# First two full attentions computed by key columns instead of by query rows

### Which function is being tuned?

```python
q, k, v = heads(x @ Wq), heads(x @ Wk), heads(x @ Wv)      # 16 heads of 8, 1024 rows
scores = einsum('bhqd,bhkd->bhqk', q, k) / sqrt(8)
scores = scores + bias(distance)                           # layer 0
scores = where(causal, scores, -inf)                       # layer 1
out = einsum('bhqk,bhkd->bhqd', softmax(scores), v) @ Wo
x = layernorm(x + out)
```

### Which lines change?

Both layers' attention goes from `attention_phase` to a new `column_attention_phase`, and `heads_finish_phase` to `turned_finish_phase`. Scores are computed twice. A "unit" is one head and 128 queries: TensorE makes the row of scores and VectorE finds its least value, and nothing else is done with the row. A "step" is four heads, 512 queries and 128 keys: TensorE makes the same scores with keys on the partitions, with the row's least value as two more operand rows (50 rows in all), ScalarE takes the exponential from PSUM into SBUF, and TensorE multiplies it by v with the four heads in four groups of 32 output rows, with a column of ones beside v for the sum. Layer 0 has 128 units and 64 steps, layer 1 has 128 units and 48 steps. Where the distance bias is not constant, 256 queries for each key tile, it is added by three bfloat16 matmuls with the identity; elsewhere it is a constant of the exponential's instruction, so an exponential may be in two parts. In layer 0 there are 27 such bias matmuls for a head, 432 in all. The transposes of the probabilities, the scaling and the copies of transposed tiles are gone; the output is normalised after one transpose for each of 8 groups. Two heads lie in one operand tile, in partitions 0 to 63 and 64 to 127, and all heads are loaded at the start. Column scores pass through three PSUM banks. Twenty units are done before the first step, and the rest are spread over the steps.

```diff
...
         def split(eng, n):
             eng.wait_ge(full_ready[n], BANKS)
-            source = full[n][:].rearrange("p (t n) -> p t n", n=P)
-            if n == 0 and buckets is not None:
-                source = source[:, :, ::-1]
-            by_tile = [x[:].rearrange("p (t n) -> p t n", n=P) for x in (part[n][0], rest[n])]
-            eng.tensor_copy(by_tile[0], source).then_inc(parts_ready[n], 1)
+            source = full[n][:, ::-1] if n == 0 and buckets is not None else full[n][:]
+            eng.tensor_copy(part[n][0][:], source).then_inc(parts_ready[n], 1)
             eng.wait_ge(parts_ready[n], 1)
-            eng.tensor_tensor(by_tile[1], source, by_tile[0], ALU.subtract)
+            eng.tensor_tensor(rest[n][:], source, part[n][0][:], ALU.subtract)
             eng.drain()
             eng.tensor_copy(part[n][1][:], rest[n][:]).then_inc(parts_ready[n], 1)
...
@@ -327,8 +324,8 @@
                     sp.dma_start(dram[j], part[n][p][:]).then_inc(stored, 16)
             if buckets is not None:
-                sp.wait_ge(vec_ready, 4)
-                sp.dma_start(vec_dram, vec[:]).then_inc(stored, 16)
+                sp.wait_ge(above_ready, 1)
+                sp.dma_start(vec_dram, above[:]).then_inc(stored, 16)
                 n_stored += 1
...
@@ -379,6 +376,9 @@
                 dve.tensor_copy(nbq[:, 1:2], bcol[:, 1:2])
             dve.drain().then_inc(nb_ready, 1)
             split(dve, 0)
+            if buckets is not None:
+                dve.wait_ge(vec_ready, 4)
+                dve.tensor_scalar(above[:], vec[:], vec[:, 2 * L - 1:2 * L], None, ALU.subtract).then_inc(above_ready, 1)
...
@@ -1398,6 +1398,453 @@
...
+Q4 = 4
+FAR = 6 * P
+NP_NEAR = 3
+NEAR = 2 * P
+HALF = 64
...
+def column_attention_phase(nc, S, name, heads, causal, operands, v_sb, O, w_out, bias_rows=None):
+    D = E // heads
+    AUG, K_ROWS = NP3 * D, NP3 * D + 2
+    QUADS, HALVES = heads // Q4, L // BANK
+    PER = BANK // P
+    N_HALF, NU = QUADS * HALVES, PER * Q4
+    BIASES, PT, LOWS, RING = 2, 3, 4, 3
+    steps = [(H, kt) for H in range(N_HALF) for kt in range(PER * (H % HALVES + 1) if causal else NT)]
+    units = [(H, PER * (H % HALVES) + qt, hh) for H in range(N_HALF) for qt in range(PER) for hh in UNIT_ORDER]
+    first_step = [min(n for n, s in enumerate(steps) if s[0] == H) for H in range(N_HALF)]
+    last_step = [max(n for n, s in enumerate(steps) if s[0] == H) for H in range(N_HALF)]
+    def first_col(n):
+        H, kt = steps[n]
+        return max(0, P * kt - BANK * (H % HALVES)) if causal else 0
+    def far_cols(n):
+        H, kt = steps[n]
+        return min(BANK, max(0, FAR - P * kt - BANK * (H % HALVES))) if bias_rows is not None else 0
+    def near_cols(n):
+        H, kt = steps[n]
+        return (far_cols(n), min(BANK, max(0, FAR + NEAR - P * kt - BANK * (H % HALVES)))) if bias_rows is not None else (0, 0)
+    def n_keys(qt):
+        return P * (qt + 1) if causal else L
...
+    def spread():
+        cost = [n_keys(qt) + 2 * P for _, qt, _ in units]
+        width = [Q4 * (BANK - first_col(n) + 2 * P) for n in range(len(steps))]
+        ahead = NU + 4
+        until = first_step[-1] - 2
+        ends, at = [], ahead
+        for n in range(len(steps)):
+            goal = sum(cost[:ahead]) + (sum(cost) - sum(cost[:ahead])) * min(1.0, sum(width[:n + 1]) / sum(width[:until + 1]))
+            due = max([NU * (H + 1) for H in range(N_HALF) if first_step[H] <= n + 3], default=0)
+            while at < len(units) and (at < due or sum(cost[:at]) + cost[at] / 2 <= goal):
+                at += 1
+            ends.append(at)
...
+    for H in range(N_HALF):
...
+    ring = [("rows", H) for H in rows_at[-1]]
+    for n in range(len(steps) + TAIL):
+        if n < len(steps):
+            ring += [("column", (n, hh)) for hh in COLUMN_ORDER]
+        ring += [("rows", H) for H in rows_at[n]] + [("out", H) for H in out_at[n]]
...
+    with ExitStack() as ctx:
+        sb, sem, ps = phase_tools(nc, ctx, name)
+        qT = [sb(f"qT{b}", [P, L], BF16) for b in range(heads // 2)]
+        kT = [sb(f"kT{b}", [P, L], BF16) for b in range(heads // 2)]
+        v = sb("v", [P, NT, heads, D + 1])
...
+        low, high = sb("low", [P, LOWS, PER, Q4]), sb("high", [P, LOWS, PER, Q4], BF16)
+        rows, least = sb("rows", [P, LOWS, PER, Q4, 2]), sb("least", [2 * Q4, 2, BANK], BF16)
+        pT = [sb(f"pT{b}", [P, Q4, BANK]) for b in range(PT)]
+        U, turned = sb("U", [P, 2, BANK]), sb("turned", [P, 2, BANK])
+        inv = sb("inv", [P, 2, PER, Q4])
...
+            bias = [sb(f"bias{b}", [P, BIAS_COLS]) for b in range(BIASES * Q4)]
+            far = sb("far", [P, heads])
+            near_parts, near_rest = [sb(f"near_parts{h}", [P, NP_NEAR, NEAR], BF16) for h in range(heads)], sb("near_rest", [P, NEAR])
+            near_ready = [sem(f"near_ready{b}") for b in range(BIASES * Q4)]
+            zoned, filled, parted, far_ready = sem("zoned"), sem("filled"), sem("parted"), sem("far_ready")
...
+        @block.sync
+        def _(sp):
+            def load_bias(g):
+                for hh in range(Q4):
+                    b, row = g % BIASES * Q4 + hh, bias_rows[Q4 * g + hh, :]
+                    if g >= BIASES:
+                        sp.wait_ge(lows, (g - BIASES + 1) * HALVES * NU)
+                        sp.wait_ge(parted, 3 * (Q4 * (g - BIASES) + hh + 1))
+                    sp.dma_start(bias[b][:, FAR - 1:FAR + NEAR], bass.AP(row.tensor, row.offset + FAR - 1, [[1, P], [1, NEAR + 1]])).then_inc(near_ready[b], 16)
+            def load_operands(g):
+                for hh in UNIT_ORDER:
+                    h, b = Q4 * g + hh, tile_of(g, hh)
+                    if hh % 2:
+                        sp.wait_ge(minus_ones if b < 2 else other_minus_ones, b + 1 if b < 2 else b - 1)
+                    for dst, dram in ((qT[b], operands[0]), (kT[b], operands[1])):
+                        sp.dma_start(dst[HALF * (hh % 2):HALF * (hh % 2) + AUG, :], dram[:, h * D:(h + 1) * D, :]).then_inc(qk_ready[b], 16)
+            def load_rows(H):
+                g, hf = divmod(H, HALVES)
+                sp.wait_ge(row_copied, H + 1)
+                for hh in range(Q4):
+                    base = HALF * (hh % 2) + AUG
+                    sp.dma_start(qT[tile_of(g, hh)][base:base + 2, hf * BANK:(hf + 1) * BANK], least[2 * hh:2 * hh + 2, H % 2, :]).then_inc(rows_in, 16)
+            for g in range(QUADS):
+                load_operands(g)
+                if bias_rows is not None and g < BIASES:
+                    load_bias(g)
+            w, w_dram = w_out
+            sp.dma_start(w, w_dram).then_inc(w_loaded, 16)
+            for H in range(N_HALF):
+                load_rows(H)
+                if bias_rows is not None and H % HALVES == 1 and BIASES <= H // HALVES + 1 < QUADS:
+                    load_bias(H // HALVES + 1)
+            sp.wait_ge(w_loaded, 16)
+            sp.wait_ge(rows_in, 16 * Q4 * N_HALF)
...
+        @block.gpsimd
+        def _(pool):
+            for b in range(2, heads // 2):
+                pool.memset(kT[b][:], -1.0).then_inc(other_minus_ones, 1)
+            pool.memset(v[:], 1.0)
+            pool.drain()
+            pool.tensor_copy(v[:, :, :, 0:D], v_sb[:].rearrange("p t (h d) -> p t h d", d=D)).then_inc(v_ready, 1)
+            if bias_rows is not None:
+                pool.wait_ge(zoned, 1)
+                for g in range(QUADS):
+                    for hh in UNIT_ORDER:
+                        h, b = Q4 * g + hh, g % BIASES * Q4 + hh
+                        pool.wait_ge(near_ready[b], 16 * (g // BIASES + 1))
+                        pool.tensor_copy(bias[b][:, 0:FAR - 1], bias[b][:, FAR - 1:FAR].broadcast_to([P, FAR - 1])).then_inc(filled, 1)
+                    for hh in range(Q4):
+                        h, b = Q4 * g + hh, g % BIASES * Q4 + hh
+                        x, to = bias[b][:, FAR:FAR + NEAR], near_parts[h]
+                        pool.tensor_scalar(far[:, h:h + 1], bias[b][:, FAR - 1:FAR], -1.0, None, ALU.mult).then_inc(far_ready, 1)
+                        pool.tensor_copy(to[:, 0, :], x).then_inc(parted, 1)
+                        pool.drain()
+                        pool.tensor_tensor(near_rest[:], x, to[:, 0, :], ALU.subtract)
+                        pool.drain()
+                        pool.tensor_copy(to[:, 1, :], near_rest[:]).then_inc(parted, 1)
+                        pool.drain()
+                        pool.tensor_tensor(to[:, 2, :], near_rest[:], to[:, 1, :], ALU.subtract).then_inc(parted, 1)
+                        pool.drain()
...
+            def unit(u):
+                H, qt, hh = units[u]
+                g, rows_of = H // HALVES, half_of(hh, AUG)
+                b, m = tile_of(g, hh), n_keys(qt)
+                pe.wait_ge(qk_ready[b], 64)
+                if u >= 2:
+                    pe.wait_ge(lows, u - 1)
+                for j in range(0, m, BANK):
```

(197 more changed lines are left out.)

78 lines of the change are left out of this document (added).

### Where does the old version spend its time?

One profiled execution on the slowest core, in us unless ns is written; L12 is line 12 of the kernel. 1 busy time (PEld: TensorE's weight loads), 2 busy tenths in 40 slices (PEclk: granted clock), 3 DMA queues, 4 the chain that ended last, 5 costly groups with the idle time before them and its releaser, 6 DMA issues. The chain is left out here.

```text
span 3237.9 us, 53443 instructions; the slowest of 8 cores (3222.7 to 3237.9 us)
## 1 busy us (share of the span) xinstructions
PE 2608.9 (81%) x17024; PEld 1827.9 (56%) x17024; DVE 2130.9 (66%) x6060; ACT 1951.3 (60%) x4650; POOL 828.3 (26%) x797
## 2 busy tenths in 40 slices
PE   6999587874995234699999999979448989989896
PEld 3555366662554122366666666656336777777775
DVE  4999477665993999267777777622335666666664
ACT  4999376753881232267777777623216777777773
POOL 1000245421000488100000000000035555555550
PEclk7999799996996666589999999989658999999997
DMA  3222100001000122211011101010020000000000
GB/s 99 68 67 63 64 1 1 1 1 52 17 20 18 39 78 78 54 28 28 16 28 28 29 14 35 1 53 1 17 78 2 27 28 13 23 15 27 8 1 4
DMA packets 77087, 99.27 MB, mean 31 GB/s; under 512 B 11181, under 2 KB 60890, under 8 KB 75610
## 3 DMA queue, kind: packets, MB, share of 16 engines
q1 hardware_dynamic: 76554, 95.33, 10.2%
q0 software_dynamic: 256, 0.52, 0.1%
HBM read 70.73 MB, written 25.10 MB: 30 GB/s over the span
## 5 line engine op out<-in xcount | busy, mean ns | idle before, releaser
L578 PE MATMUL l2a_att_ps<-l2a_att_kT,l2a_att_qT 68*128 68x512 f32 (+3 forms) x1536 | 579.3, 517 | 18.2 <-DMA l2a_att_kT<-l2a_k_node 18.2
L578 PEld LDWEIGHTS l2a_att_ps<-l2a_att_kT,l2a_att_qT 68*128 68x128 f32 x1536 | 275.1, 199 | 232.5 <-issue 202.0
L652 ACT ACTIVATE l2a_att_other<-l2a_att_ps 128x512 f32<-128x512 f32 (+3 forms) x384 | 184.7, 490 | 243.6 <-PE l2a_att_ps L578 243.6
L713 DVE TENSOR_TENSOR l2a_att_s<-l2a_att_ps,l2a_att_other 128x512 f32<-128x512 f32 (+3 forms) x384 | 208.5, 555 | 155.4 <-ACT l2a_att_other L652 151.9
L718 DVE CUSTOM_DVE_ANT_0 l2a_att_s<-l2a_att_s,mask 128x128 f32<-128x128 f32 (+7 forms) x256 | 194.2, 759 | 34.8 <-issue 1.4
L1285 DVE CUSTOM_DVE_ANT_0 l3f_layers_s<-l3f_layers_ps,l3f_layers_mask 128x160 f32<-128x160 f32 x384 | 108.8, 321 | 145.8 <-PE l3f_layers_ps L1127 139.5
L641 ACT ACTIVATE l2a_att_s<-l2a_att_s,l2a_att_least 128x128 f32<-128x128 f32 (+7 forms) x256 | 197.8, 773 | 0.0
L548 POOL COPY l2a_att_weight<-l2a_weight 128x16 f32<-128x16 f32 x16 | 10.6, 665 | 691.6 <-PE l2a_att_ps L609 691.5
L1247 ACT ACTIVATE l3f_layers_s<-l3f_layers_s,l3f_layers_low 128x160 f32<-128x160 f32 x384 | 160.3, 418 | 16.0 <-DVE l3f_layers_low L1285 14.5
L1076 PE MATMUL l3f_layers_ps<-l3f_layers_wqkv,l3f_layers_hT 128*128 128x512 f32 x288 | 157.2, 687 | 14.8 <-DMA l3f_layers_wqkv<-in_L_ffn_Wqkv 14.1
L1148 PE MATMUL l3f_layers_ps<-l3f_layers_v,l3f_layers_pT 128*128 128x64 f32 x768 | 142.5, 268 | 31.6 <-ACT l3f_layers_pT L1261 30.3
(11 more groups left out here) (531 smaller groups left out, 6819.2 us busy)
## 6 DMA issues: line engine op xcount, KB each, us to landing
l0a_att_bias<-l0a_vec SPq DMA_DIRECT2D x16, 960.0 KB
l3f_layers_wqkv<-in_L_ffn_Wqkv SPq DMA_DIRECT2D x6, 1536.0 KB, 6.6
l2a_q<-l2a_route_q_stage SPq DMA_DIRECT2D x8, 1024.0 KB, 5.3
l2a_k<-l2a_route_k_stage SPq DMA_DIRECT2D x8, 1024.0 KB, 5.3
l2a_att_qT<-l2a_q SPq DMA_DIRECT2D x16, 512.0 KB
l2a_att_kT<-l2a_k SPq DMA_DIRECT2D x16, 512.0 KB
l2f_w<-in_L_ffn_W SPq DMA_DIRECT2D x2, 2048.0 KB
l3f_layers_wo<-in_L_ffn_Wo SPq DMA_DIRECT2D x6, 512.0 KB, 4.3
```

The lines of the kernel that those rows point to most:

```text
L578: mm = pe.matmul(banks[:, c, 0:w], qT[b][0:K, at:at + P], kT[b][0:K, c * L + k0:c * L + k0 + w], start=True, stop=True)
L652: act.activation(other[:, use % 2, 0:w], unit_banks(use)[:, 1, 0:w], ACT.Copy).then_inc(other_ready, 1)
L713: dve.tensor_tensor(x[:, k0:k0 + w], banks[:, 0, 0:w], other[:, use % 2, 0:w], ALU.min).then_inc(unit_read, 1)
```

### How long did it take before?

| what | before |
|---|---|
| time, median of 3 | 3242.14 us |
| the profiled execution, slowest core's span | 3237.9 us |
| cores' spans | 3222.7 to 3237.9 us |
| layer 0: projection, attention, finish | 9 to 44, 44 to 346, 346 to 360 us |
| layer 1: start of attention, attention, finish | from 763, 776 to 986, 986 to 1000 us |
| engine busy share of the whole span: TensorE, VectorE, ScalarE, GpSimd | 81%, 66%, 60%, 26% |

### What was predicted before the run?

TensorE was to limit layer 0, with three engines near each other in layer 1; savings of 52 us in layer 0 and 70 in layer 1 gave 3242 - 122 = 3120 us, range 3085 to 3170.

### What happened to the run time?

Change in run time: +4.6%.

The kernel after takes 3405.68 us (median of 6 runs), the kernel before 3242.94 us beside it. The ratio is 1.046, with a 95% interval of 1.040 to 1.052: it is slower by 4.6%, where 3.8% faster was forecast. Runs in which one die was disturbed are left out of every ratio here, but not of the medians. The profiled execution has a span of 3389.3 us.

What follows compares the result with a forecast made beforehand.

Steps and rivals of the forecast that it cites:

- TensorE's work in layer 0: Layer 0 attention: products, scores made twice and bias matmuls take 250 us at most, about 235 if wide products save weight loads.
- 118 us of scores: Layer 0, TensorE: 512 score matmuls at an estimated 0.23 us each, back to back, take 118 us.
- 82 of products: Layer 0, TensorE: the products by v are kept, at 82 us, while transposes of 138 us go.
- 50 of bias matmuls: Layer 0, TensorE: 432 bias matmuls of at most half a score matmul's width take about 50 us.
- 155 us forecast: Layer 0, VectorE: only the least score is kept, 128 x 1.213 = 155 us.
- about 184: Layer 0, ScalarE: one of two passes goes; 256 exponentials take 154 us, divided exponentials and copies add about 30.
- this work runs at the clock of before, 0.97: Both attentions, TensorE: the prediction prices matmuls by time and states no clock or change of it.
- the four heads' wide products run side by side, or else 3300 us: Both attentions: if not side by side, layer 0 takes about 370 us, layer 1 about 200; chance of slower 0.05.
- the twenty units ahead cost 12 us: Layer 0's start: twenty units run at VectorE's pace, 24 us with half of TensorE's time unused, adding 12 us.
- 52 less: Layer 0 attention: expected to take 250 us, 52 less than 302 us.
- layer 1 takes 140 us: Layer 1 attention: 140 us, 70 less than 210; TensorE 112, ScalarE about 105, VectorE about 110, imperfect overlap, start and drain.
- the new finish and the extra step before the bias is stored cancel: Outside the attention stretches: the new finish and VectorE's extra step before the bias is stored about cancel.

### Why was the prediction wrong?

The forecast was 3120 us. The median measured was 3405.68 us and the profiled run took 3391.4 us; the ratio to the kernel before was 1.046. The claims of the forecast, one by one.

**That TensorE's work in layer 0 comes to 235 to 250 us, and that it becomes the limit.** The amount was right. TensorE was busy for 21 us at a granted clock of 0.50 and 286 us at 0.80, which is about 239 us at full clock. With all 128 rows in use and the bias tiles asked for sooner it was busy for 22 us at 0.59 and 227 us at 1.00, which is 240. The single terms (118 us of scores, 82 of products, 50 of bias matmuls) are not confirmed by that: the 0.23 us for a score matmul was an estimate, and the 82 us came from a group whose busy time overlaps that of other groups. That the sum came out is in part luck. The engine did become the limit. VectorE (155 us forecast, 162 measured) and ScalarE (about 184 and 172) were relieved as forecast.

**That this work runs at the clock of before, 0.97.** This is the step that failed, and the main cause of the slower kernel. It was never said: each matmul was priced from rows near full clock, and a fall of the clock was put at nothing. After the change the granted clock was 0.80 in layer 0's main part (all but the units that run ahead) and 0.56 in layer 1's, although TensorE was busy for 84% and 89% of them. The kernel before ran its score matmuls over 128 rows, 80 of them zeros; the change put two heads in one tile and ran them over 48 and 50 rows. With the same number of matmuls and the same waits, but all 128 rows in use, the clock came back to 0.94 and 0.92, and the time fell from 1.046 to 1.009 times the kernel before: 124 us less in the two attentions of the profiled cores, 133 on average of the eight. With 48 and 50 rows again in layer 1 alone, one head in a tile, layer 1 fell back to 0.53 and the ratio to 1.035. Products of 32 columns instead of 9 left the clock down (0.75 and 0.54), and so did asking for the bias tiles sooner, which takes out TensorE's longest stops (0.76 in layer 0 on average of the cores, as without it). Two things about the cause stay open. No run tells the number of rows from the half of the array that 48 or 50 rows leave unused. And in the run with all rows in use the added rows held zeros in one operand and the other head's values in the second; zeros in both stood only in the kernel before, beside transposes over 128 rows.

The Trainium skill, page "TensorE: Matmul & The Clock Gate", section "HAM oscillation", puts a lost clock down to gaps in which TensorE is idle. Here the measurement decides otherwise: from 280 to 285 us it was busy for 5.00 us at 0.50, removing gaps did not raise the clock, and with all rows in use TensorE was idle for 22% of layer 1's main part at 0.92, where it had been idle for 11% at 0.56.

**That the four heads' wide products run side by side, or else 3300 us.** They did: 512 products of 512 columns took 85 us at a clock of 0.80, and 67 us at 1.00, against 82 us for 2048 narrow ones before. The rival named for a slower end was not the one that came.

**That the twenty units ahead cost 12 us over TensorE's own work, and the rest overlaps.** Too small. In layer 0 the units ahead took 41 us instead of 24, since the first had to wait for bias tiles that come through a DMA and a fill by GpSimd (11 us), and the first column scores for the least values (4 us). Later, the bias tiles of the third and fourth four heads came too late twice. Asking for them sooner brought 13 us on the average core while the score matmuls used 48 or 50 rows, and nothing in the time of the slowest core (ratio 1.049 with it, 1.046 without). Once all rows were in use it brought 29 us on the core compared, 24 us on average of six. With both edits, layer 0's attention was 296 us, where 52 less than the 297 before would be 245.

**That layer 1 takes 140 us.** With all rows in use it took 201 us. TensorE was busy for 151 us, where 112 was forecast: the 128 matmuls that add the diagonal mask (26 us) and the turning of the least values and the sums (14 us) were not counted, and the clock was 0.92. Most of the other 50 us are the units ahead, 23 us with TensorE half idle, and the handover between halves, 29 us in all, about 4 us for each half.

**That the new finish and the extra step before the bias is stored cancel.** Right: the first score matmul came at 49.4 instead of 48.0 us, and the stretches from the attention to the transposes of x took 2 us more and 1 us less.

So of the 271 us between the forecast and the profiled run, about 124 are the clock and 29 the late bias tiles. The rest, about 118, is what the kernel with both edits (all rows in use, bias tiles asked for sooner) still lacks: in layer 0 51 us, most of it the longer start (14) and the handovers (29); in layer 1 66 us, of which 39 are busy time of TensorE above the forecast. With both edits the two attentions took 296 and 200 us against 297 and 205 before, and the ratio was 1.006 (1.003 to 1.0095): these two edits take the loss away and bring no gain.

### What carries over to other kernels?

Price TensorE at a clock, and ask whether the change alters what its matmuls fill, not only how long they stream. Rows that add nothing to the result may be what keeps the clock up: packing 48-row matmuls into row halves freed SBUF, saved no streaming time (0.39 us for a score matmul of 512 columns near full clock, with 48 rows as with 128), and took the clock from 0.97 to 0.56 in layer 1. When the time of the slowest core does not move, look at the stage on every core before calling an edit worthless: the earlier bias tiles brought 13 us there at the low clock and 24 us at the high one. Measure such a pair of edits together, not each alone.

### What did the runs show of the hardware?

- TensorE can be busy for all of a stretch in the profile and be granted half its clock in it (5.00 of 5.00 us at 0.50). In the same schedule the granted clock of layer 1's main part was 0.90 to 0.92 over the cores with score matmuls over 128 rows, and 0.53 to 0.61 with 48 and 50 rows. Zeros in the added rows of one operand were enough; zeros in both were not tried in this schedule.
- Columns of the stationary operand did not do the same here: 32 in place of 9 left it at 0.54 in layer 1.
- At a given clock the rows do not change a matmul's duration: 512 columns took 0.39 us near full clock over 48 or 50 rows and over 128.
- One of the two instructions of a float32 product of 128 rows, 9 columns and 512 streamed columns takes 0.60 us at full clock (the least in the trace is 592 ns), and in four groups of output rows they overlap, to 131 ns each at a clock of 1.00 and 167 ns at 0.80.
